# The end of a four-block transformer: scaling on ScalarE, means on GpSimd, and the last chunk in three parts

## The diff under test

For the third and the fourth chunk ScalarE multiplies each output tile by its reciprocal root, from PSUM into SBUF, without subtracting the mean. GpSimd adds the mean times the reciprocal root to `owed`, as in the earlier blocks, and VectorE does only the addition. The last chunk is done in three parts (two tiles, one, one) with statistics and outputs in tiles of their own, and its last tile is written to another PSUM bank. In the list, `ADD3:2` moves behind the statistics of the last chunk's first part.

```diff
+        y_l = sb(ph, "y_l", [P, TC, D], F32)
+        stats_l = sb(ph, "stats_l", [P, TC, 6], F32)
+        mv_l = sb(ph, "mv_l", [P, TC, 2], F32)
+        rstd_l = sb(ph, "rstd_l", [P, TC], F32)
...
-                "UP:3.3 ADD3:1 DOWN3:2.1 DOWN3:2.2 DOWN3:2.3 DOWN3:3.0 STAT3:2 DOWN3:3.1 ADD3:2 DOWN3:3.2 "
-                "DOWN3:3.3 STAT3:3.0 STAT3:3.1 ADD3:3.0 ADD3:3.1 ").split():
+                "UP:3.3 ADD3:1 DOWN3:2.1 DOWN3:2.2 DOWN3:2.3 DOWN3:3.0 STAT3:2 DOWN3:3.1 DOWN3:3.2 "
+                "DOWN3:3.3 STAT3:3.0 ADD3:2 STAT3:3.1 STAT3:3.2 ADD3:3.0 ADD3:3.1 ADD3:3.2 ").split():
...
+        PARTS = (slice(0, 2), slice(2, 3), slice(3, 4))
...
-            return slice(0, TC) if len(s) == 2 else slice(TC // 2 * s[2], TC // 2 * (s[2] + 1))
+            return slice(0, TC) if len(s) == 2 else PARTS[s[2]]
+        LATE_ADDS = [s for s in ORDER if s[0] == "ADD3" and s[1] >= NC // 2]
+        scaled = {("STAT3", *s[1:]): n + 1 for n, s in enumerate(LATE_ADDS)}
+        def moments(s):
+            return (stats_o, mv_o, rstd_o) if len(s) == 2 else (stats_l, mv_l, rstd_l)
+        def scaled_in(s):
+            return y if len(s) == 2 else y_l
...
+        def tile_of(source, i):
+            if source == ("DOWN3", NC - 1) and i == TC - 1:
+                return ps[:, 0, 0:D]
+            return slot_of(source)[:, i * D:(i + 1) * D]
...
-                        if s == ("DOWN3", NC - 1, TC // 2 - 1):
-                            last.then_inc(half_made, 1)
+                        if s[0:2] == ("DOWN3", NC - 1) and i + 1 in [part.stop for part in PARTS[:-1]]:
+                            last.then_inc(part_made, 1)
...
+                    elif s in LATE_ADDS:
+                        stat = ("STAT3", *s[1:])
+                        rstd = moments(s)[2]
+                        act.wait_ge(out_rstd, outs[stat] + 1)
+                        if len(s) == 2:
+                            act.wait_ge(x_final, adds[("STAT3", c - 1)])
+                        for i in range(part_of(s).start, part_of(s).stop):
+                            last = nc.scalar.activation(scaled_in(s)[:, i, :], tile_of(("DOWN3", c), i), ACT.Copy,
+                                                        scale=rstd[:, i:i + 1])
+                        last.then_inc(y_made, 1)
...
-                        rstd(mv_o[:, part_of(s), 1], rstd_o[:, part_of(s)], 1.0, out_rstd)
-                        if kind != "STAT3":
+                        rstd(mv[:, part, 1], dst[:, part], 1.0, out_rstd)
+                        if kind != "STAT3" or s in scaled:
                             pool.wait_ge(out_rstd, outs[s] + 1)
-                            tiles = slice(TC * c, TC * (c + 1))
-                            then(pool, "pool", nc.gpsimd.tensor_tensor(owes[:], mv_o[:, :, 0], rstd_o[:], ALU.mult))
-                            nc.gpsimd.tensor_tensor(owed[:, tiles], owed[:, tiles], owes[:], ALU.add).then_inc(owed_done, 1)
+                            tiles = slice(TC * c + part.start, TC * c + part.stop)
+                            then(pool, "pool", nc.gpsimd.tensor_tensor(owes[:, part], mv[:, part, 0], dst[:, part], ALU.mult))
+                            nc.gpsimd.tensor_tensor(owed[:, tiles], owed[:, tiles], owes[:, part], ALU.add).then_inc(owed_done, 1)
...
-                        if s[2:] == (0,):
-                            dve.wait_ge(half_made, 1)
+                        if len(s) == 3 and s[2] + 1 < len(PARTS):
+                            dve.wait_ge(part_made, s[2] + 1)
                         else:
                             dve.wait_ge(slot_made, filled[source])
-                        if outs[s]:
-                            dve.wait_ge(x_final, outs[s] - (s[2:] == (1,)))
-                        if outs[s]:
+                        if outs[s] and len(s) == 2:
+                            dve.wait_ge(x_final, outs[s])
                             dve.wait_ge(owed_done, min(outs[s], 3 * NC))
...
-                            for i in range(part.start, part.stop):
-                                last = nc.vector.tensor_scalar(y[:, i, :], src[:, i, :], mv_o[:, i, 0:1], rstd_o[:, i:i + 1],
-                                                               ALU.subtract, ALU.mult)
-                            last.then_inc(slot_free, 1)
-                            dve.wait_ge(*freed[source])
-                            dve.wait_ge(owed_done, 3 * NC)
+                            if s in LATE_ADDS:
+                                dve.wait_ge(y_made, scaled[stat])
+                                dve.wait_ge(owed_done, 3 * NC + scaled[stat])
+                            else:
+                                for i in range(TC):
+                                    last = nc.vector.tensor_scalar(y[:, i, :], src[:, i, :], mv_o[:, i, 0:1], rstd_o[:, i:i + 1],
+                                                                   ALU.subtract, ALU.mult)
+                                last.then_inc(slot_free, 1)
+                                dve.wait_ge(*freed[source])
+                                dve.wait_ge(owed_done, 3 * NC)
                             for i in range(part.start, part.stop):
                                 t = TC * c + i
-                                last = nc.vector.scalar_tensor_tensor(x[:, t, :], x[:, t, :], owed[:, t:t + 1], y[:, i, :],
+                                last = nc.vector.scalar_tensor_tensor(x[:, t, :], x[:, t, :], owed[:, t:t + 1], scaled_in(s)[:, i, :],
                                                                       ALU.subtract, ALU.add)
                             last.then_inc(x_final, 1)
```

More of the change, by code:

```diff
@@ L414, in sandwich @@
                 freed[(BEFORE["STAT" + s[0][-1]], *s[1:])] = x_final, adds[("STAT" + s[0][-1], *s[1:])]
-            elif s[0] in ("STAT1", "ADD3") or s[0].startswith("LOW"):
+            elif s[0] == "STAT1" or s[0] == "ADD3" and s not in LATE_ADDS or s[0].startswith("LOW"):
                 last_reads += 1
@@ L467, in sandwich @@
         q_scaled = sem("q_scaled")
-        half_made = sem("half_made")
+        part_made = sem("part_made")
+        y_made = sem("y_made")
         stored = sem("stored")
@@ L694, in stage @@
                         i = s[2]
-                        to = slot_of(s)[:, i * D:(i + 1) * D]
+                        to = tile_of((kind, c), i)
                         if kind == "DOWN3":
@@ L1071, in stage @@
                     elif kind.startswith("STAT"):
+                        _, mv, dst = moments(s)
+                        part = part_of(s)
                         pool.wait_ge(out_stats, outs[s] + 1)
-                        rstd(mv_o[:, part_of(s), 1], rstd_o[:, part_of(s)], 1.0, out_rstd)
-                        if kind != "STAT3":
+                        rstd(mv[:, part, 1], dst[:, part], 1.0, out_rstd)
+                        if kind != "STAT3" or s in scaled:
                             pool.wait_ge(out_rstd, outs[s] + 1)
-                            tiles = slice(TC * c, TC * (c + 1))
-                            then(pool, "pool", nc.gpsimd.tensor_tensor(owes[:], mv_o[:, :, 0], rstd_o[:], ALU.mult))
-                            nc.gpsimd.tensor_tensor(owed[:, tiles], owed[:, tiles], owes[:], ALU.add).then_inc(owed_done, 1)
-                            pool.wait_ge(owed_done, outs[s] + 1)
+                            tiles = slice(TC * c + part.start, TC * c + part.stop)
+                            then(pool, "pool", nc.gpsimd.tensor_tensor(owes[:, part], mv[:, part, 0], dst[:, part], ALU.mult))
+                            nc.gpsimd.tensor_tensor(owed[:, tiles], owed[:, tiles], owes[:, part], ALU.add).then_inc(owed_done, 1)
+                            pool.wait_ge(owed_done, 3 * NC + scaled[s] if s in scaled else outs[s] + 1)
                     elif kind.startswith("LNS"):
@@ L1224, in stage @@
                         source = (BEFORE[kind], c)
-                        src = slot_of(source).rearrange("p (i d) -> p i d", d=D)
                         part = part_of(s)
-                        if s[2:] == (0,):
-                            dve.wait_ge(half_made, 1)
+                        stats, mv, _ = moments(s)
+                        if len(s) == 3 and s[2] + 1 < len(PARTS):
+                            dve.wait_ge(part_made, s[2] + 1)
                         else:
                             dve.wait_ge(slot_made, filled[source])
-                        if outs[s]:
-                            dve.wait_ge(x_final, outs[s] - (s[2:] == (1,)))
-                        if outs[s]:
+                        if outs[s] and len(s) == 2:
+                            dve.wait_ge(x_final, outs[s])
                             dve.wait_ge(owed_done, min(outs[s], 3 * NC))
-                        src = src[:, part]
+                        src = [tile_of(source, i) for i in range(part.start, part.stop)]
                         if kind == "STAT1":
                             row = sd_b[:].unsqueeze(1).broadcast_to([P, TC, D])
```

(7 more changed lines are left out.)

## What the kernel has to compute

```python
def _L1_ffn_ref(x, w1, b1, w2, b2):
    w1q = _bit_quant(w1)
    w2q = _bit_quant(w2)
    h = jnp.einsum('bsd,fd->bsf', x, w1q) + b1
    h = jax.nn.gelu(h, approximate=False)
    return jnp.einsum('bsf,df->bsd', h, w2q) + b2

x = L0_attn_X                      # (2, 1024, 256)
...
x = x + _layernorm(_L1_ffn_ref(_layernorm(x, axis=-1), L1_ffn_w1, ...), axis=-1)
return x
```

## Baseline

| | us |
|---|---|
| time before, median of 3 (lowest, highest) | 516.1 (514.2, 516.94) |
| profiled execution, its own time | 518.08 |
| its span | 516.3 |
| TensorE matmuls busy | 438.0 |
| VectorE busy | 392.5 |
| ScalarE busy | 302.4 |
| GpSimd busy | 241.9 |

### Profiler output for the unedited kernel

How to read it: one execution, slowest core, us unless ns; L and a number is a source line. 1 busy time by engine, 2 the same in 40 slices (tenths; PEclk the granted TensorE clock), 3 DMA queues, 4 the chain that set the end, 5 groups by cost and what they waited for, 6 DMA issues and landing times. The chain is left out here.

```text
span 516.3 us, 9195 instructions
## 1 busy us (share of the span) xinstructions
PE 438.0 (85%) x3418; PEld 209.7 (41%) x3418; DVE 392.5 (76%) x806; ACT 302.4 (59%) x453; POOL 241.9 (47%) x326
## 2 busy tenths in 40 slices
PE   1798858888888888888788969999799877889993
PEld 1463322222222222222132536746367344446673
DVE  4948987898988898989823475769955978766667
ACT  2387735686867786868567542264534545676550
POOL 5864716214241424141643382575572223498871
PEclk9999957999998999999898999999999999799998
DMA  8946600021314031412011210000000000000112
GB/s 282 299 148 174 171 13 0 3 69 41 96 35 103 27 93 37 102 28 50 19 24 43 66 21 1 0 2 2 0 1 0 1 1 2 1 2 0 42 42 81
DMA packets 23756, 27.35 MB, mean 53 GB/s; under 512 B 7296, under 2 KB 18560, under 8 KB 23712
## 3 DMA queue, kind: packets, MB, share of 16 engines
q1 hardware_dynamic: 22608, 25.85, 17.9%
q10 hardware_dynamic: 1104, 0.92, 0.6%
HBM read 17.97 MB, written 6.55 MB: 48 GB/s over the span
## 5 line engine op out<-in xcount | busy, mean ns | idle before, releaser
L1322 DVE TENSOR_REDUCE parts<-ps 128x4 f32<-128x512 f32 x288 | 179.7, 683 | 22.9 <-PE ps L755 21.0
L1044 ACT ACTIVATE probs<-ps 128x1024 f32<-128x1024 f32 (+1 forms) x192 | 143.9, 814 | 51.1 <-PE ps L780 50.7
L1208 POOL TENSOR_SCALAR_AFFINE_SELECT probs<-probs 128x512 f32<-128x512 f32 x64 | 42.9, 670 | 125.8 <-ACT probs L1044 125.8
L801 PE MATMUL ps<-probs,v_aug 128*32 128x512 f32 (+3 forms) x768 | 85.9, 521 | 2.2 <-POOL probs L1208 1.9
L1099 POOL TENSOR_TENSOR h_lo<-h,h_hi 128x512 f16<-128x512 f32 x64 | 74.6, 1194 | 14.0 <-ACT h_hi L449 10.6
L755 PE MATMUL ps<-k_st,q_st 48*128 48x128 f16 (+2 forms) x640 | 58.4, 270 | 21.6 <-DVE parts L1322 19.9
L780 PE MATMUL ps<-q_st,k_st 50*128 50x512 f16 (+3 forms) x384 | 54.7, 342 | 7.8 <-ACT probs L1044 6.3
L755 PEld LDWEIGHTS ps<-k_st,q_st 48*128 48x128 f16 x640 | 24.9, 96 | 69.3 <-DVE parts L1322 47.3
L925 ACT ACTIVATE act_out<-ps,sg_sb 128x512 f32<-128x512 f32 x32 | 22.0, 687 | 43.3 <-PE ps L644 43.3
L1312 DVE SCALAR_TENSOR_TENSOR h<-ps,su_sb,act_out 128x512 f32<-128x512 f32 x32 | 23.7, 743 | 23.4 <-ACT act_out L925 23.4
L780 PEld LDWEIGHTS ps<-q_st,k_st 50*128 50x128 f16 x384 | 15.0, 96 | 56.7 <-ACT probs L1044 42.7
(11 more groups left out here) (150 smaller groups left out, 829.5 us busy)
## 6 DMA issues: line engine op xcount, KB each, us to landing
qk_scratch<-qk SPq DMA_DIRECT2D x32, 128.0 KB
rec_b<-rec_scratch SPq DMA_DIRECT2D x32, 128.0 KB, 2.7
x<-in_x SPq DMA_DIRECT2D x4, 512.0 KB, 7.6
q_st<-qk_scratch SPq DMA_DIRECT2D x16, 128.0 KB, 2.7
k_st<-qk_scratch SPq DMA_DIRECT2D x16, 128.0 KB, 2.5
attn<-o_sb SPq DMA_DIRECT2D x32, 64.0 KB, 2.3
out_x<-x SPq DMA_DIRECT2D x3, 512.0 KB, 2.9
w12f<-in_w1t SPq DMA_DIRECT2D x1, 1024.0 KB, 12.0
```

Of the source, the lines that this page charges most:

```text
L801: last = nc.tensor.matmul(ps_o[32 * h:32 * h + 32, at:at + w], v_aug[:, tile, VW * head:VW * head + 32], probs[:, n % 3, h, 0:w], start=j ...
L1044: nc.scalar.activation(probs[:, n % 3, 2 * pair:2 * pair + 2, 0:w], ps_s[:, pair, :, 0:w], ACT.Exp, scale=0.25 / (QS * QS)).then_inc(exp_d ...
L1208: nc.gpsimd.affine_select(out=tri, in_=tri, compare_op=ALU.is_ge, fill=0.0, base=0, pattern=[[0, QUAD], [1, P]], channel_multiplier=-1).th ...
L1322: nc.vector.tensor_reduce(dst, src, axis=AX_X, op=ALU.max).then_inc(max_read, 1)
```

## Timing with the edit

The edit hardly moved the run time (-0.45%).

| | before | after |
|---|---|---|
| median of 20 runs each, us | 517.43 | 514.90 |
| lowest, highest, us | 514.2, 521.21 | 512.33, 516.96 |
| span of the profiled execution, us | 516.3 | 514.2 |

The ratio of the times is 0.9955, with a 95% interval of 0.9939 to 0.9972: the changed kernel is 0.45% faster, between 0.28% and 0.61%.

The account below looks back on a forecast made before the run. The prediction took the end of the program as the bound, with VectorE 5.6 us behind TensorE. VectorE ending 2.0 us sooner, at 511.8, and perhaps 0.1 us from the store gave 514.1 us, range 512.5 to 516.2.

Parts of the forecast that it names:

- VectorE would end 2.0 us sooner: End of the program: VectorE's last addition done at 511.8 in place of 513.77, 2.0 us earlier.
- a smaller last store: After VectorE's last addition: a store half as large was to give perhaps 0.1 us.
- The third chunk's additions: VectorE near the end of the program: additions for the third chunk done at about 507.5.
- the third tile's statistics: VectorE, second part of the last chunk: statistics done at 508.1.
- its work on GpSimd: GpSimd, second part of the last chunk: four operations (0.31 + 0.6 + 0.31 + 0.31) done at 509.7.
- the last tile's statistics: VectorE, last tile: statistics done at 508.9, then waiting for GpSimd's work on the part before.
- the reciprocal root of its variance: GpSimd, last tile: root there at 510.6.
- the scaling: ScalarE, last tile: done at 511.1, estimated at 0.4 us and a hand-over of 0.1.
- the mean: GpSimd, last tile: the means done at 511.2.
- the last addition: VectorE, last tile: its one addition with its wait done at 511.8.
- The way to the other side: ScalarE's first scaling or GpSimd's added operations take about 1.5 us more each part: 517.5 us; chance of slower 0.06.

## Afterwards

### Why the prediction was right

The forecast was that VectorE would end 2.0 us sooner and that a smaller last store would give perhaps 0.1 us, out of 516.1 us. Measured were 514.90 us against 517.43 us, a ratio of 0.9955 (0.9939 to 0.9972), and 2.07 us between TensorE's end and the end of the span in the two traces. The mechanism was right; that the sum came out within 0.1 us of the traces is in part luck, since two misses cancel (below). The level of the forecast, 514.1, is 0.8 us below the measured time, because the median of three runs that it started from was itself 1.3 us below the median of twenty; the difference of the medians, 2.5 us, made up for part of that.

In what follows the tail is the stretch from the end of TensorE's last matmul to the end of VectorE's last addition, and the store is the rest of the span.

**The main cause.** At the end of the program VectorE was the queue that ended last. Behind TensorE's last matmul it worked 5.56 us almost without a pause. The change takes four scalings of the third chunk (1.90 us) and four of the last one (two times 0.99 us) from it, and puts the statistics of the last chunk's first two tiles into the time in which VectorE used to scale the third chunk: they start at 504.51 in place of 507.84. The third chunk's additions themselves are done only 0.2 us sooner (507.55 in place of 507.75), because ScalarE's four scalings took 1.57 us, nearly as long as VectorE's 1.90. VectorE's end fell to 3.85 us behind TensorE, and the store behind it from 2.53 to 2.17 us, with one tile to carry in place of two.

**Neither half works alone.** With the scaling and the means back on VectorE, everything else kept, the kernel took 517.58 us against 518.13 us (ratio 0.9992, 0.9975 to 1.001) and the tail was 5.72 us: VectorE's queue was full to the end. With the offload kept and the third chunk's additions back in front of the last chunk's statistics, it took 517.60 us against 518.13 us (0.9990, 0.9968 to 1.0012) and the tail was 6.02 us: VectorE stood idle for 3.24 us waiting for ScalarE, and in the last 1.4 us of it statistics could have been taken. The prediction counted the offload and the order together and did not say that each depends on the other.

**The steps of the sum.** The prediction followed the last chunk's second part (its third tile) and its last tile through the engines. The third chunk's additions were forecast to be done at 507.5 (measured 507.55), the third tile's statistics at 508.1 (508.11), its work on GpSimd at 509.7 (509.79), the last tile's statistics at 508.9 (508.86), the reciprocal root of its variance at 510.6 (510.84), the scaling at 511.1 (511.34), the mean at 511.2 (511.38), and the last addition at 511.8 (512.03). The only term off by more than 0.1 us on the way is the last root: I took 0.6 us for the power of one column and no hand-over in front of GpSimd's first operation, and it took 0.65 us behind a gap of 0.09 us; the rest came over from the tile before, which was 0.09 us late. For ScalarE's scaling of one tile the prediction put 0.4 us and a hand-over of 0.1 us without a row to show them; measured were 0.47 and 0.03 us, together the same. The store gave 0.36 us where I had said perhaps 0.1, without a row for it: the wait for the last store to land, as the trace shows it for SyncE, fell from 1.8 us with 256 KB to 1.4 us with 128 KB. The trace before held a better figure: stores of 512 KB landed 2.9 us after their issue and those of 256 KB 2.1 us, which makes 0.4 us for every 128 KB. The two misses, 0.23 us too early and 0.26 us too little, cancel. The Trainium skill, "DMA: Bandwidth & Descriptors", section "Anatomy of one DMA — SWDGE (gpsimd) path", splits the time of a transfer that GpSimd issues into a fixed part of about 2.0 us and one that grows with the bytes; the stores here are issued by SyncE, and they land 2.1 us after the issue with 256 KB and 1.8 us with 128 KB, so by this trace the whole of such a transfer takes about that fixed part, or less. No run here has a store issued by GpSimd.

**What took back part of the gain.** GpSimd is the new bound. Its four operations for a tile take 1.5 us, those of the last tile stand behind those of the tile before, and they begin 1.0 us after the last tile's statistics are there. With the two operations for the mean of the tile before left out, the tail was 0.67 us shorter in one profiled execution, 3.18 us in place of 3.85.

**The third part.** With two parts of two tiles the tail was 4.42 us and the store 2.55 us, 0.95 us more together than with three. So nearly half of the gain needs the smaller last part, by one profiled execution of each kernel. By itself it gives nothing that shows in the time: the kernel with VectorE scaling again kept the three parts and was no faster.

**The way to the other side.** The prediction named a late start of ScalarE after its long idling, or slow GpSimd operations, at 1.5 us a part. Neither came: ScalarE began within 0.03 us of the root's end after 5.87 us of idling, and scaled four tiles in 1.57 us; GpSimd's two added operations, from the first one's start to the second one's end, took 0.56 us for the third tile of the last chunk and 0.46 us for the fourth.

**What stays open.** Which of the two offloads, the third chunk's or the last one's, brings how much was not tried, and neither were the last chunk's own tiles for statistics and outputs. The last tile in another PSUM bank was not tried apart from the rest: with the tile in the slot's own bank, VectorE would read one tile of a bank while TensorE writes the other. The Trainium skill, "PSUM — Partial Sum Buffer", section "PSUM bank collisions raise a hardware error", says that two engines in one bank and quadrant at a time are an error and not merely a wait; no run here shows it.

### What to carry to other kernels

At the end of a program, find the engine whose queue is still full after the last matmul, and move work off it and reorder its queue together: here an operation handed to another engine left a wait behind, and without something ready in front of that wait the time was lost again. Cut the last piece small, for the chain and for the last store, and then count the operations of the engine that takes the work over, since some small operations cost nearly the same for one column as for four (GpSimd's multiplication: 0.19 and 0.20 us). Judge a gain of 0.4% by the stretch between two fixed points of the trace, for spans of single executions differ by more than that.

### What the runs showed of the hardware

GpSimd's small multiplications hardly depended on the width: in the changed kernel the multiplication for the means took 0.20 us on four columns and 0.19 us on one. The power did: 1.04 us on four columns, 0.58 us on one.

GpSimd's small operations took longer while VectorE was adding SBUF tiles: the power of two columns took 0.91 us in the changed kernel, under the third chunk's additions, and 0.72 us in the kernel that differs from it by the third chunk's additions put back in front, where VectorE was taking statistics from PSUM and then idle. It also took 0.72 us in the kernel with the scaling put back on VectorE, beside that scaling, which reads one tile from PSUM. This row is of the kernel with the additions in front:

```profile
509.28 0.72 POOL L1095 TENSOR_TENSOR rstd_l<-rstd_l,minus_half 128x2 f32<-128x2 f32 x1
```

And this one of the changed kernel:

```profile
506.03 0.91 POOL L1095 TENSOR_TENSOR rstd_l<-rstd_l,minus_half 128x2 f32<-128x2 f32 x1
```

The Trainium skill, "GPSIMD Engine Reference", section "1. Specifications", says that GpSimd shares its SBUF interfaces with VectorE and that VectorE's instructions with two SBUF inputs are among those that contend with it; the trace agrees, with 0.19 us lost on this operation.

Beside GpSimd's larger operations VectorE lost time in its turn: four of the same additions took 1.67 us at the end of the program and 4.45 us in an earlier stage, while GpSimd subtracted tiles of 128x512. These are the changed kernel's rows of that stage:

```profile
494.56 4.45 DVE L1299 SCALAR_TENSOR_TENSOR x<-x,owed,y 128x256 f32<-128x256 f32 x4
492.56 7.47 POOL L1135 TENSOR_TENSOR h_lo<-h,h_hi 128x512 f16<-128x512 f32 x6
```

TensorE's end differed by over 3 us between single executions of kernels that differ only at their end (505.19 us at a mean granted clock of 0.969 over the span, 508.48 us at 0.959); why the granted clock differed is open. The stretch behind TensorE's end was set by the queues of the other engines.
